# Six loads of sixteen partitions for each query and key stack, from a scratch laid out by features

## The chip, the cores and the metric

The kernel runs on one core of a Trainium2 chip. The metric is the device time of one execution in microseconds (us). Beside it stands one profiled execution, whose trace is read here.

## What is computed

A two-layer decoder on x of shape (8, 512, 256), float32, with 16 heads of 16 features. Three of its six parts are attentions, and only they matter here:

```python
q = silu(x @ Wq.T); k = silu(x @ Wk.T); v = silu(x @ Wv.T)      # first, causal, on layernorm(x)
scores = einsum(q / (|q| + eps), k / (|k| + eps)) * (|q| * q_scale) * (|k| * k_scale)
q, k, v = x @ Wq + bq, ctx @ Wk + bk, ctx @ Wv + bv             # second (masked) and third
out = softmax(q k^T [/ sqrt(16)]) v @ Wo [+ bo];  x = x + out
```

Between the second and the third lie a mixture of experts and a retention block, after the third a quantised linear layer.

## The kernel before

The phases run one after the other, each in a block of its own that all engines enter and leave together: `phase_start`, then for each attention `phase_project`, `phase_core` and an output phase.

`phase_start` (L148) issues on SP the loads of x (L168, 1 MB, and L169, 3 MB) and two copies of the bias columns into a DRAM scratch with their order turned, element by element (L171). Its block ends when SP has issued them.

`phase_project` loads the three weights (L281) and a small table: for the first attention the factors of the heads (L285, two loads), for the others the biases in four loads out of the columns scratch (L291) and the value bias (L292). PE, ACT and DVE wait for all of these together. ACT then copies the query and key weights with their columns permuted (L498), so that a row of the product is feature e of head h at partition e * 16 + h. PE transposes the normalised x (L351) and multiplies (L370); q and k are each split into three bfloat16 parts (high, middle, low: L471, L565, L476, L323) and stored by SP (L302), one DMA of 384 KB for each half of q and k, into `k.split`, laid out [batch, q or k, part, feature, head, token]. For k the parts stand in reverse order (`part_at`). In the first attention the norms of q and k are computed with a matrix `head_of` (L438), combined on DVE over 64 partitions (L548 to L554), and spread back by PE with `spreadT` (L381), made at the start from `spread` (L388, L503).

`phase_core` goes through 8 batches of 16 heads. A head's query and key are stacks of 96 partitions: six row groups of 16 features, which pair the parts of q with those of k so that one bfloat16 product (L965) gives the float32 accuracy wanted. The layout above makes the row groups of consecutive parts contiguous, so a stack is filled with three DMAs, of 48, 32 and 16 partitions (`REPS`), for q (L727) and for k (L732). A piece that lies together in DRAM is 8 heads x 512 tokens x 2 bytes = 8 KB in a half load, 4 KB in the quarter loads of the first batch.

What sets the order: SP issues the loads of batch n + 2 during batch n, the first half of the heads after half of its steps, the second half after all of them, then the values (L743). Between them SP moves, for each quad of four heads, the sums of the exponentials (L754), the kept reciprocals (L759), their spread over partitions (L766) and the result (L772). In the first batch of a core SP loads q and ACT loads k, by quarters. DVE takes the maximum of each row of the scores (L1149 masked or causal, L1152 otherwise); POOL splits it into parts (L874 to L880); PE turns them (L977); ACT copies them (L1100) and sends them by a DMA of its own into partitions 96 to 98 of the query stack (L1105, `core_maxrow`), 12 KB per quad. PE waits for that DMA before the first transposed product of the quad (L1004). POOL also multiplies by the spread reciprocals (L885).

```python
REPS = [(0, 3), (3, 2), (5, 1)]
pe.wait_ge(s_mrow[q % 2], nth * 32 + q // 2 * 16 + 16)      # the row of maxima, ahead of scores_t
if p == 2 and left == 2:
    sp.wait_ge(s_t[1], nth * STEPS + STEPS // 2)
    load_half(0, nth + 2, par)
```

Of the kernel before, what the change touches and what calls it, by code (L numbers as in the profile page):

```python
# [5 lines left out]
F32 = mybir.dt.float32  # L6
BF16 = mybir.dt.bfloat16
# [7 lines left out]
P = 128  # L15
# [12 lines left out]
REPS = [(0, 3), (3, 2), (5, 1)]  # L28


def part_at(s, part):

    return part if s == 0 else 2 - part
# [11 lines left out]
SEM_BASE, SEM_BANK = 99, 68  # L45
# [105 lines left out]
def phase_start(k, x_dram, columns):  # L151
# [9 lines left out]
    k.columns = {name: nc.dram_tensor(f"columns_{name}", [2, D], F32, kind="Internal").ap() for name in columns}  # L161
    k.columns_kept = k.ctx.enter_context(nc.semaphore("columns_kept", num=k.next_own_sem()))
# [60 lines left out]
NORMS = 64  # L223
# [13 lines left out]
def phase_project(k, tag, w, ctx_dram=None):  # L237
# [6 lines left out]
    with Phase(k, tag) as ph:  # L244

        ps = ph.banks()
        wq, wk, wv, wqe, wke = (ph.sb(x, [P, KC, D]) for x in ("wq", "wk", "wv", "wqe", "wke"))
        s_we = ph.sem("weights_by_feature")
# [7 lines left out]
        if own:  # L256
            square = [ph.sb(f"square{j}", [P, N]) for j in range(4)]

            root, ratio, factor = (ph.sb(x, [NORMS, N]) for x in ("root", "ratio", "factor"))
            head_of = ph.sb("head_of", [P, 32])  # L260
            spread = ph.sb("spread", [P, 2, P])
            spreadT = ph.sb("spreadT", [P, 2, P])
# [13 lines left out]
        w_all = 16 * (5 if own else 8)  # L276
        with nc.Block() as block:
            @block.sync
            def _(sp):
                for dst, src in ((wq, w["q"]), (wk, w["k"]), (wv, w["v"])):  # L280
                    sp.dma_start(dst[:, :, :], rows(src)).then_inc(s_w, 16)  # L281
                if own:
                    sp.wait_ge(s_same, 1)
                    for s in range(2):
                        sp.dma_start(small[32 * s:32 * s + H, 0:1], w["factors"].rearrange("(h e) (s g) -> s e g h", e=HD, s=2)[s, 0],  # L285
                                     allow_slow_non_contiguous=True).then_inc(s_w, 16)
                else:
                    sp.wait_ge(k.columns_kept, 16 * len(k.columns))
# [19 lines left out]
            def _(pool):  # L308
                ph.clear_others(pool)
                if own:  # L310

                    nc.gpsimd.memset(small[:, :], 0.0).then_inc(s_same, 1)
                    nc.gpsimd.memset(head_of[:, :], 0.0).then_inc(s_same, 1)
# [5 lines left out]
                def low(it, par):  # L319
                    for j, (s, m) in enumerate(QK4):  # L320
                        pool.wait_ge(s_rest[par], it * 4 + j + 1)
                        pool.wait_ge(s_mid[par], it * 4 + j + 1)
                        nc.gpsimd.tensor_tensor(parts[par][:, s, m, part_at(s, 2), :], rest[j][:, :], parts[par][:, s, m, part_at(s, 1), :],  # L323
# [17 lines left out]
            def _(pe):  # L341
# [22 lines left out]
                def products(j, it, par):  # L364
                    s, m = QK4[j]
                    src, ww = (xnT, wqe) if s == 0 else (xnT if own else cxT, wke)
# [7 lines left out]
                def spread_factors(j, it, par):  # L374
# [6 lines left out]
                    nc.tensor.matmul(ps[6 + j % 2][:, :], spreadT[0:NORMS, QK4[j][0], :], factor[:, :], start=True, stop=True).then_inc(s_bc[par], 1)  # L381
# [3 lines left out]
                if own:  # L385
                    pe.wait_ge(s_spread, 3)
                    for s in range(2):
                        last = nc.tensor.transpose(ps[7][:, s * P:(s + 1) * P], spread[:, s, :], k.ident[:, :])  # L388
# [3 lines left out]
                for it, par, b, first, left in pipelined(pe):  # L392
                    if own:
                        pe.wait_ge(s_spread, 5)
                    if first:
                        pe.wait_ge(s_we, 2 * KC)
# [35 lines left out]
                    if own:  # L432
# [4 lines left out]
                        for j, (s, m) in enumerate(QK4):  # L437
                            last = nc.tensor.matmul(ps[0][32 * s:32 * s + 32, :], head_of[:, :], square[j][:, :], start=(m == 0), stop=(m == 1))  # L438
# [6 lines left out]
            def _(act):  # L445
# [22 lines left out]
                def high(j, it, par):  # L468
                    act.wait_ge(s_sc[par] if own else s_ev[par], it * 4 + j + 1)
                    s, m = QK4[j]  # L470
                    nc.scalar.activation(parts[par][:, s, m, part_at(s, 0), :], qk[par][j][:, :], ACT.Copy).then_inc(s_hi[par], 1)  # L471

                def middle(j, it, par):
                    act.wait_ge(s_rest[par], it * 4 + j + 1)
                    s, m = QK4[j]
                    nc.scalar.activation(parts[par][:, s, m, part_at(s, 1), :], rest[j][:, :], ACT.Copy).then_inc(s_mid[par], 1)  # L476
# [19 lines left out]
                for dst, src in ((wqe, wq), (wke, wk)):  # L496
                    for c in range(KC):
                        nc.scalar.activation(dst[:, c, :].rearrange("p (e h) -> p e h", h=H), src[:, c, :].rearrange("p (h e) -> p e h", e=HD),  # L498
                                             ACT.Copy).then_inc(s_we, 1)
                copies_x(0, 0)  # L500
                if own:
                    act.wait_ge(s_spread, 4)
# [1635 lines left out]
```

## Time and profile before

| what | value |
|---|---|
| time, median of 3 runs | 2817.84 us (2811.43 to 2824.08) |
| the profiled execution's own time | 2826.22 us |
| its span, first to last instruction | 2824.5 us |
| mean granted TensorE clock | 0.899 |
| busy: PE, DVE, ACT, POOL | 2296.0, 1539.2, 1244.7, 740.6 us |
| DMA packets, bytes | 222552, 341.84 MB |

The shares are means over stages that differ much; what an edit is worth is read in its stage. In the rows below, a line of the timeline has the start, the duration, the engine, the source line, the operation with its tiles and their count, and in brackets the idle time before it with what ended it. SPq and ACTq are the DMA issues of SyncE and ScalarE.

### The profile page before, as it was taken

Reading aid. Unit: us, or ns where it says so; the run is one execution under the profiler, and the core shown is the slowest. Engines: PE = TensorE matmul, PEld = TensorE weight load, DVE = VectorE, ACT = ScalarE, POOL = GpSimd, SP = SyncE. Lnnn points to the kernel's source line nnn. Section 1 sums busy time; section 2 is a strip of 40 time slices with the busy share of each in tenths; the row PEclk is TensorE's granted clock in tenths of the full one; section 3 lists DMA queues with packets and bytes.
Section 4 is the critical chain, followed back from the end, with each engine's and each line's share of the span. In section 5 each row is a group of like instructions: output and inputs, shape, how many; then the busy total and the mean of one; then the engine's idle time right before and its main releaser. Section 6 shows DMA issues by size and latency. Waiting matters only on the chain. (4 is left out here: it accounts for less than half of the span.)

```text
span 2824.5 us, 44961 instructions
## 1 busy us (share of the span) xinstructions
PE 2296.0 (81%) x12452; PEld 1206.4 (43%) x12453; DVE 1539.2 (54%) x4210; ACT 1244.7 (44%) x1912; POOL 740.6 (26%) x898
## 2 busy tenths in 40 slices
PE   5968879848769999996809999489996789999834
PEld 2423434425513333331608999256664422222223
DVE  4756657615457776771620000246635578878557
ACT  3644546513626665663103333123324647767700
POOL 3541212212442222211440000354433511111122
PEclk9978999978969999998859999699998879999966
DMA  4457565423773554532555555210003765545222
GB/s 91 148 160 149 131 150 127 109 83 127 261 151 90 127 123 110 121 97 67 158 186 197 186 180 171 71 38 0 0 0 130 250 133 133 121 118 136 70 75 66
DMA packets 222552, 341.84 MB, mean 121 GB/s; under 512 B 44460, under 2 KB 144300, under 8 KB 214188
## 3 DMA queue, kind: packets, MB, share of 16 engines
q1 hardware_dynamic: 188700, 267.89, 35.5%
q10 hardware_dynamic: 30608, 63.58, 7.0%
q0 software_dynamic: 3072, 8.39, 0.9%
q8 instruction: 69, 1.13, 0.2%
q14 instruction: 103, 0.84, 0.1%
HBM read 226.03 MB, written 111.81 MB: 120 GB/s over the span
## 5 line engine op out<-in xcount | busy, mean ns | idle before, releaser
L1085 ACT ACTIVATE core_probs<-core_t 128x1024 f32<-128x1024 f32 (+3 forms) x768 | 684.5, 915 | 439.0 <-PE core_t L1007 190.8
L965 PE MATMUL core_s<-core_ks,core_qs 96*128 96x512 bf16 (+3 forms) x1536 | 513.9, 374 | 113.0 <-DMA core_ks<-qk_split 60.6
L1004 PE MATMUL core_t<-core_qs,core_ks 99*128 99x512 bf16 (+3 forms) x1536 | 485.0, 361 | 32.3 <-DMA core_qs<-core_maxrow 31.0
L1149 DVE CUSTOM_DVE_ANT_0 core_scratch<-core_s,core_add_q 128x512 f32<-128x512 f32 x512 | 341.6, 690 | 159.9 <-PE core_s L965 136.3
L965 PEld LDWEIGHTS core_s<-core_ks,core_qs 96*128 96x128 bf16 x1536 | 147.1, 99 | 545.1 <-DVE core_rowmax L1149 240.2
L991 PE MATMUL core_o<-core_probs,core_vs 128*32 128x512 f32 (+3 forms) x3072 | 372.5, 557 | 1.0 <-ACT core_probs L1085 0.9
L1152 DVE TENSOR_REDUCE core_rowmax<-core_s 128x1 f32<-128x512 f32 x512 | 324.8, 682 | 71.7 <-PE core_s L965 64.7
L1149 DVE CUSTOM_DVE_ANT_0 core_scratch<-core_s,core_ahead_q 128x128 f32<-128x128 f32 (+3 forms) x512 | 236.5, 487 | 119.4 <-PE core_s L965 102.4
L874 POOL CAST core_maxpart<-core_rowmax 128x16 bf16<-128x16 f32 x96 | 18.9, 196 | 903.7 <-issue 392.8
L1004 PEld LDWEIGHTS core_t<-core_qs,core_ks 99*128 99x128 bf16 x1536 | 147.8, 99 | 162.3 <-issue 40.0
L1007 PE MATMUL core_t<-core_one_k,core_neg_ident 128*128 128x512 bf16 x512 | 196.0, 383 | 0.0
L1665 DVE TENSOR_TENSOR moe_y<-moe_bank,moe_b 128x256 f32<-128x256 f32 x39 | 16.6, 424 | 323.7 <-PE moe_bank L1606 323.7
L885 POOL TENSOR_TENSOR core_turned<-core_turned,core_over 128x512 f32<-128x512 f32 x96 | 121.8, 1271 | 150.6 <-DMA core_over<-attn_recips 146.8
L323 POOL TENSOR_TENSOR proj_parts<-proj_rest,proj_parts 128x512 bf16<-128x512 f32 x96 | 121.7, 1295 | 111.1 <-ACT proj_parts L476 110.6
L1594 PE MATMUL moe_bank<-moe_xT,moe_w1t 128*128 128x128 f32 x1248 | 147.7, 277 | 2.9 <-DMA moe_w1t<-in_moe_w 2.4
L1594 PEld LDWEIGHTS moe_bank<-moe_xT,moe_w1t 128*128 128x128 f32 x1248 | 147.0, 194 | 5.6 <-issue 3.1
L1606 PE MATMUL moe_bank<-expert_w,moe_hidT 128*128 x624 | 141.0, 379 | 0.0
L1632 ACT ACTIVATE moe_xT<-moe_bank 128x256 f32<-128x256 f32 x39 | 14.9, 383 | 242.6 <-PE moe_bank L1583 242.6
L1606 PEld LDWEIGHTS moe_bank<-expert_w,moe_hidT 128*128 128x128 f32 x624 | 115.6, 190 | 14.1
L991 PEld LDWEIGHTS core_o<-core_probs,core_vs 128*32 128x32 f32 x3072 | 61.0, 108 | 138.1 <-issue 76.7
L1790 PE MATMUL ret_bank<-ret_w,ret_g 128*128 128x256 f32 x512 | 115.4, 384 | 0.8 <-ACT ret_g L1838 0.8
L565 DVE TENSOR_TENSOR proj_rest<-proj_qk,proj_parts 128x512 f32<-128x512 f32 x96 | 79.6, 845 | 63.2 <-ACT proj_parts L471 59.1
(223 smaller groups left out, 3206.2 us busy)
## 6 DMA issues: line engine op xcount, KB each, us to landing
moe_w1t<-in_moe_w ACTq DMA_DIRECT2D x39, 1024.0 KB, 4.9
qk_split<-proj_parts SPq DMA_DIRECT2D x96, 384.0 KB, 2.7
v_heads<-proj_v SPq DMA_DIRECT2D x24, 1024.0 KB, 5.0
core_vs<-v_heads SPq DMA_DIRECT2D x24, 1024.0 KB, 11.1
core_over<-attn_recips SPq DMA_DIRECT2D x96, 256.0 KB
attn_turned<-core_turned SPq DMA_DIRECT2D x96, 256.0 KB, 7.4
core_qs<-qk_split SPq DMA_DIRECT2D x42, 384.0 KB, 5.5
core_ks<-qk_split SPq DMA_DIRECT2D x42, 384.0 KB, 8.5
```

What stands on the lines that cost most here:

```text
L323: nc.gpsimd.tensor_tensor(parts[par][:, s, m, part_at(s, 2), :], rest[j][:, :], parts[par][:, s, m, part_at(s, 1), :], ALU.subtract).then_ ...
L885: nc.gpsimd.tensor_tensor(turned[pb][q][:, :], turned[pb][q][:, :], over[q % 2][:, :], ALU.mult).then_inc(s_norm, 1)
L965: nc.tensor.matmul(s_bank[slot_of(u) % RING_BANKS][:, 0:n], qs[par][0:SROWS, h, i * P:(i + 1) * P], ks[par][0:SROWS, h, 0:n], start=True, ...
L991: last = nc.tensor.matmul(o_bank[j * VW:(j + 1) * VW, c0:N], vs[par][:, kt, (4 * q + j) * VW:(4 * q + j + 1) * VW], probs[s % 2][:, j, c0: ...
L1004: last = nc.tensor.matmul(out, ks[par][0:MROWS, h, kt * P:(kt + 1) * P], qs[par][0:MROWS, h, c0:N], start=True, stop=not masked)
L1007: last = nc.tensor.matmul(out, neg_ident[:, :], one_k[par][:, kt, :], start=False, stop=True)
L1085: nc.scalar.activation(probs[s % 2][:, 2 * pair:2 * pair + 2, c0:N], t_bank[pair][:, :, c0:N], ACT.Exp, scale=scale).then_inc(s_exp[pair], 1)
L1149: nc.vector.tensor_tensor_reduce(out=scratch[slot_of(u) % RING_BANKS][:, 0:n], in0=bank[:, 0:n], in1=add, scale=1.0, scalar=-3.0e38, op0=A ...
L1152: nc.vector.reduce_max(out, bank[:, 0:n], AX.X).then_inc(s_max, 1)
L1594: last = nc.tensor.matmul(ps[1 + 2 * par + half][:, f * P:(f + 1) * P], w1t[par][:, c, at:at + P], xT[par][:, c, :], start=(c == 0), stop= ...
L1606: last = nc.tensor.matmul(ps[5 + par][:, 0:D], hidT[par][:, c, :], k.w2[:, ds(e, 1), c, :], start=(c == 0), stop=(c == FC - 1))
L1790: last = nc.tensor.matmul(ps[6 + i // 2][:, (i % 2) * D:(i % 2 + 1) * D], g[:, f, i * P:(i + 1) * P], w2[:, f, :], start=(f == 0), stop=(f ...
```

## The change

The scratch `k.split` is laid out [batch, q or k, part, head * 16 + feature, token], as the products come without a permutation of the weights. The permuting copies, the columns scratch and the reversed parts of k go. Each row group of a stack becomes a load of its own, of 16 partitions, whose pieces in DRAM are 1 KB (one head's feature, 512 tokens). A half load is six loads of q and six of k, issued in turns, q's from row group 0 on, k's from row group 3 on.

```diff
-REPS = [(0, 3), (3, 2), (5, 1)]
+Q_REPS = [(0, 0), (1, 0), (2, 0), (3, 1), (4, 1), (5, 2)]
+K_REPS = [(0, 0), (1, 1), (2, 2), (3, 0), (4, 1), (5, 0)]
+K_ORDER = K_REPS[3:] + K_REPS[:3]
...
-            for name, src in columns.items():
-                sp.dma_start(k.columns[name].rearrange("s (g p) -> (s g) p", p=P), src.rearrange("p j -> j p"), allow_slow_non_contiguous=True
-                             ).then_inc(k.columns_kept, 16)
...
                 if own:
-                    sp.wait_ge(s_same, 1)
-                    for s in range(2):
-                        sp.dma_start(small[32 * s:32 * s + H, 0:1], w["factors"].rearrange("(h e) (s g) -> s e g h", e=HD, s=2)[s, 0],
-                                     allow_slow_non_contiguous=True).then_inc(s_w, 16)
+                    sp.dma_start(small[:, :], w["factors"]).then_inc(s_w, 16)
                 else:
-                    sp.wait_ge(k.columns_kept, 16 * len(k.columns))
-                    for j, (s, m) in enumerate(QK4):
-                        src = k.columns[tag][s].rearrange("(h e) -> e h", e=HD)[m * (HD // 2):(m + 1) * (HD // 2), :]
-                        sp.dma_start(small[:, j:j + 1], src, allow_slow_non_contiguous=True).then_inc(s_w, 16)
+                    sp.dma_start(small[:, :], w["bqk"]).then_inc(s_w, 16)
...
-                        sp.dma_start(k.split[ds(b, 1), s, :, m * (HD // 2):(m + 1) * (HD // 2), :, :].rearrange("b c e h t -> (e h) (b c) t"),
+                        sp.dma_start(k.split[ds(b, 1), s, :, m * P:(m + 1) * P, :].rearrange("b c p t -> p (b c) t"),
                                      parts[par][:, s, m, :, :]).then_inc(s_st[par], 16)
...
-                    nc.tensor.matmul(ps[6 + j % 2][:, :], spreadT[0:NORMS, QK4[j][0], :], factor[:, :], start=True, stop=True).then_inc(s_bc[par], 1)
+                    nc.tensor.matmul(ps[6 + j % 2][:, :], spreadT[:, j, :], factor[:, :], start=True, stop=True).then_inc(s_bc[par], 1)
...
-                for dst, src in ((wqe, wq), (wke, wk)):
-                    for c in range(KC):
-                        nc.scalar.activation(dst[:, c, :].rearrange("p (e h) -> p e h", h=H), src[:, c, :].rearrange("p (h e) -> p e h", e=HD),
-                                             ACT.Copy).then_inc(s_we, 1)
...
-                    nc.vector.scalar_tensor_tensor(out=factor[:, :], in0=ratio[:, :], scalar=small[0:NORMS, 0:1], in1=root[:, :], op0=ALU.mult, op1=ALU.mult).then_inc(s_fac[par], 1)
+                    nc.vector.tensor_tensor(factor[:, :], ratio[:, :], root[:, :], ALU.mult).then_inc(s_fac[par], 1)
...
-        def load_q(eng, b, par, h0, h1, done):
-            for r, n in REPS:
-                src = k.split[ds(b, 1), 0, 0:n, :, h0:h1, :].rearrange("b c e h t -> (b c e) (h t)")
-                eng.dma_start(qs[par][r * HD:(r + n) * HD, h0:h1, :].rearrange("e h t -> e (h t)"), src).then_inc(done, 16)
...
+        def stack_loads(eng, b, par, h0, h1, reps, s, dst, done):
+            for r, part in reps:
+                src = k.split[ds(b, 1), s, part, h0 * HD:h1 * HD, :].rearrange("b (h e) t -> e (b h) t", e=HD)
+                eng.dma_start(dst[par][r * HD:(r + 1) * HD, h0:h1, :], src).then_inc(done, 16)
...
                 def load_half(half, b, par):
-                    load_q(sp, b, par, half * 8, half * 8 + 8, s_ld[half][par])
-                    load_k(sp, b, par, half * 8, half * 8 + 8, s_ld[half][par])
+                    for q_rep, k_rep in zip(Q_REPS, K_ORDER):
+                        stack_loads(sp, b, par, half * 8, half * 8 + 8, [q_rep], 0, qs, s_ld[half][par])
+                        stack_loads(sp, b, par, half * 8, half * 8 + 8, [k_rep], 1, ks, s_ld[half][par])
```

In the first attention the norm work runs over 128 partitions instead of 64: `root`, `ratio` and `factor` are [128, 512], `spread` and `spreadT` [128, 4, 128] (four transposes on PE and one copy of 512 columns on ACT at the phase's start, instead of two and 256), the factors of the heads are folded into `spread` by four DVE operations that wait for `small`, and `head_of` is made by POOL alone.

## Rows read from the trace of the kernel before

**Rows 1.** Windows by stage: busy us (count) of PE, PEld, DVE, ACT, POOL; PEclk, DMA share, GB/s
```profile
0.00:15.80 15.80, 0.00 (x0) 0.01 (x1) 0.02 (x1) 0.02 (x1) 0.73 (x7) 1.00 0.84 266
...
200.00:606.00 406.00, 320.96 (x2688) 146.96 (x2688) 246.33 (x1057) 203.44 (x321) 79.07 (x169) 0.89 0.55 127
...
2254.00:2697.00 443.00, 397.70 (x2176) 114.24 (x2176) 331.78 (x545) 286.45 (x321) 77.18 (x163) 0.92 0.49 117
```

**Rows 2.** Timeline of the start
```profile
1.33 0.56 SPq L169 DMA_DIRECT2D x_res<-in_x  x1
1.94 13.19 SPq L171 DMA_DIRECT2D columns_proj<-in_bqk  x2
...
33.87 1.97 PE L351 MATMUL proj_bank<-ident,proj_xn 128*128 128x128 f32 x8 [33.87 <-DMA proj_small<-in_factors]
...
36.00 1.06 ACT L451 ACTIVATE proj_xnT<-proj_bank 128x512 f32<-128x512 f32 x2
```

**Rows 3.** Waits over the whole span: us in total, times, longest us
```profile
PE core_t L1004 <- DMA core_qs<-core_maxrow: 31.0, 9, 6.5
```

**Rows 4.** DMA issues: count, KB each, median us from issue to landing
```profile
qk_split<-proj_parts SPq DMA_DIRECT2D x96, 384.0 KB, 2.7
...
x_res<-in_x SPq DMA_DIRECT2D x1, 3072.0 KB, 14.1
```

**Rows 5.** Timeline of the start of the second projection
```profile
654.64 2.75 SPq L291 DMA_DIRECT2D proj_small<-columns_proj  x4
...
662.90 1.97 PE L351 MATMUL proj_bank<-ident,proj_xn 128*128 128x128 f32 x8 [10.90 <-DMA proj_bv<-in_bv]
```

**Rows 6.** Groups by line: count, busy us, mean ns, idle time before and what ended it
```profile
L558 DVE TENSOR_TENSOR proj_qk<-proj_qk,proj_bank 128x512 f32<-128x512 f32 x32 | 21.4, 680 | 14.9 <-PE proj_bank L381 14.9
...
L554 DVE SCALAR_TENSOR_TENSOR proj_factor<-proj_ratio,proj_small,proj_root 64x512 f32<-64x512 f32 x8 | 8.4, 1056 | 0.7
```

**Rows 7.** Timeline of SP: a half load of the third core, without much beside it
```profile
2336.73 1.25 SPq L727 DMA_DIRECT2D core_qs<-qk_split  x3
2338.02 1.35 SPq L732 DMA_DIRECT2D core_ks<-qk_split  x3
```

**Rows 8.** DMA issues of the same half load, in narrow windows one after the other
```profile
core_qs<-qk_split SPq DMA_DIRECT2D x1, 384.0 KB, 4.6
...
core_qs<-qk_split SPq DMA_DIRECT2D x1, 256.0 KB, 5.2
core_qs<-qk_split SPq DMA_DIRECT2D x1, 128.0 KB, 5.9
...
core_ks<-qk_split SPq DMA_DIRECT2D x1, 384.0 KB, 7.6
...
core_ks<-qk_split SPq DMA_DIRECT2D x1, 256.0 KB, 8.2
core_ks<-qk_split SPq DMA_DIRECT2D x1, 128.0 KB, 8.5
```

**Rows 9.** Timelines of SP, ACT, PE, POOL around a batch's end; a PE wait in the third core
```profile
311.64 1.28 SPq L727 DMA_DIRECT2D core_qs<-qk_split  x3
312.96 1.36 SPq L732 DMA_DIRECT2D core_ks<-qk_split  x3
...
316.74 0.76 ACTq L1105 DMA_DIRECT2D core_qs<-core_maxrow  x1
...
326.43 0.61 PE L1004 MATMUL core_t<-core_qs,core_ks 99*128 99x512 bf16 x1 [3.33 <-DMA core_qs<-core_maxrow]
...
332.26 1.28 POOL L885 TENSOR_TENSOR core_turned<-core_turned,core_over 128x512 f32<-128x512 f32 x1 [6.95 <-DMA core_over<-attn_recips]
339.06 0.20 POOL L874 CAST core_maxpart<-core_rowmax 128x16 bf16<-128x16 f32 x1 [5.52 <-DVE core_rowmax L1149]
...
2445.90 0.60 PE L1004 MATMUL core_t<-core_qs,core_ks 99*128 99x512 bf16 x2 [0.61 <-DMA core_qs<-core_maxrow]
```

**Rows 10.** Windows of two batches of the first core, from one row of maxima to another
```profile
274.80:316.70 41.90, 37.68 (x339) 17.77 (x337) 30.23 (x133) 25.02 (x41) 7.08 (x19) 1.00 0.63 137
316.70:361.90 45.20, 39.36 (x339) 18.42 (x338) 30.66 (x133) 25.43 (x42) 8.35 (x20) 0.96 0.65 147
```

More of the change, by code:

```diff
@@ L148, in before, with phase_start @@
     return (pair[0], it * each + each) if par else (pair[1], it * each)
-def phase_start(k, x_dram, columns):
+def phase_start(k, x_dram):
     nc = k.nc
@@ L257, in phase_project @@
             square = [ph.sb(f"square{j}", [P, N]) for j in range(4)]
-            root, ratio, factor = (ph.sb(x, [NORMS, N]) for x in ("root", "ratio", "factor"))
+            root, ratio, factor = (ph.sb(x, [P, N]) for x in ("root", "ratio", "factor"))
             head_of = ph.sb("head_of", [P, 32])
-            spread = ph.sb("spread", [P, 2, P])
-            spreadT = ph.sb("spreadT", [P, 2, P])
+            spread = ph.sb("spread", [P, 4, P])
+            spreadT = ph.sb("spreadT", [P, 4, P])
             s_sq, s_n2, s_rt = ph.pair("square"), ph.pair("norm2"), ph.pair("root")
@@ L275, in phase_project @@
         s_st = ph.pair("stored")
-        w_all = 16 * (5 if own else 8)
+        w_all = 16 * (4 if own else 5)
         with nc.Block() as block:
@@ L322, in low @@
                         pool.wait_ge(s_mid[par], it * 4 + j + 1)
-                        nc.gpsimd.tensor_tensor(parts[par][:, s, m, part_at(s, 2), :], rest[j][:, :], parts[par][:, s, m, part_at(s, 1), :],
+                        nc.gpsimd.tensor_tensor(parts[par][:, s, m, 2, :], rest[j][:, :], parts[par][:, s, m, 1, :],
                                                 ALU.subtract).then_inc(s_lo[par], 1)
@@ L365, in products @@
                     s, m = QK4[j]
-                    src, ww = (xnT, wqe) if s == 0 else (xnT if own else cxT, wke)
+                    src, ww = (xnT, wq) if s == 0 else (xnT if own else cxT, wk)
                     pe.wait_ge(*before(s_ev, it, par, 4))
@@ L385, in _ @@
                 if own:
-                    pe.wait_ge(s_spread, 3)
-                    for s in range(2):
-                        last = nc.tensor.transpose(ps[7][:, s * P:(s + 1) * P], spread[:, s, :], k.ident[:, :])
+                    pe.wait_ge(s_spread, 5)
+                    for j in range(4):
+                        last = nc.tensor.transpose(ps[7][:, j * P:(j + 1) * P], spread[:, j, :], k.ident[:, :])
                     last.then_inc(s_spread, 1)
@@ L436, in _ @@
                         pe.wait_ge(s_sq[par], it * 4 + 4)
-                        for j, (s, m) in enumerate(QK4):
-                            last = nc.tensor.matmul(ps[0][32 * s:32 * s + 32, :], head_of[:, :], square[j][:, :], start=(m == 0), stop=(m == 1))
+                        for j in range(4):
+                            last = nc.tensor.matmul(ps[0][32 * j:32 * j + 32, :], head_of[:, :], square[j][:, :], start=True, stop=True)
                         last.then_inc(s_n2[par], 1)
@@ L475, in middle @@
                     s, m = QK4[j]
-                    nc.scalar.activation(parts[par][:, s, m, part_at(s, 1), :], rest[j][:, :], ACT.Copy).then_inc(s_mid[par], 1)
+                    nc.scalar.activation(parts[par][:, s, m, 1, :], rest[j][:, :], ACT.Copy).then_inc(s_mid[par], 1)
                 def split(it, par, outs):
@@ L564, in rests @@
                     s, m = QK4[j]
-                    nc.vector.tensor_tensor(rest[j][:, :], qk[par][j][:, :], parts[par][:, s, m, part_at(s, 0), :], ALU.subtract).then_inc(s_rest[par], 1)
+                    nc.vector.tensor_tensor(rest[j][:, :], qk[par][j][:, :], parts[par][:, s, m, 0, :], ALU.subtract).then_inc(s_rest[par], 1)
                 def back(it, par):
@@ L589, in _ @@
                         dve.wait_ge(s_spread, 1)
-                        dve.wait_ge(s_same, 2)
-                        nc.vector.tensor_reduce(head_of[:, 0:H], k.ident[:, :].rearrange("p (e h) -> p h e", h=H), AX.X, ALU.add).then_inc(s_same, 1)
                         dve.wait_ge(s_same, 3)
-                        for s in range(2):
-                            nc.vector.tensor_copy(spread[:, s, 32 * s:32 * s + 32], head_of[:, :]).then_inc(s_spread, 1)
+                        dve.wait_ge(s_w, w_all)
+                        for j in range(4):
+                            nc.vector.tensor_scalar(spread[:, j, 32 * j:32 * j + 32], head_of[:, :], small[:, j:j + 1], None,
+                                                    ALU.mult).then_inc(s_spread, 1)
                 dve.wait_ge(s_w, w_all)
```

49 lines of the change are left out of this document (21 added, 28 removed).

## The prediction

> **What bounds the kernel now.** I read the stretches by stage first [rows 1]. The time is spread: the first 15.8 us do next to nothing, the three attention cores hold some 1,400 us, and in the cores PE is the busiest engine (321 of 406 us in the first, 398 of 443 us in the third), with DMA at about half. So two things can move the end: work ahead of the first matmul, and whatever stops PE inside a core. The timeline of the start [rows 2] shows SP busy for 13.19 us with the two column copies of L171, to 15.1 us, with the weights only behind them, and PE's first transposes at 33.87 us, released by the landing of `small`. The waits [rows 3] then show what stops PE on DMA inside the cores: L1004 waits for the row of maxima (`core_maxrow` into `core_qs`), 31.0 us in 9 waits that the view gives to PE, the longest 6.5 us. The other waits of the cores (DVE's maxima) do not touch what is edited.
>
> **Start.** The change drops the column copies, so SP's block ends near 2 us and the weights are issued behind the x loads, whose larger one lands at 1.33 + 14.1 = 15.4 us [rows 2, 4]. Behind it come 768 KB of weights at about the 266 GB/s of that stretch [rows 1]: 2.9 us, and a landing of about 1 us: PE starts near 19.4 instead of 33.9 us, 14.5 us less. The bounds are 11 us (weights as slow as now once issued) and 16 us. DVE's statistics need only the first quarter of x, which lands ahead of the rest, and are done by then. Four transposes of `spread` and a copy of 512 columns replace two and 256: +0.7 us. The four ACT copies that permuted the weights cost nothing now: xnT is copied at 36.00 us, right after PE's transposes end [rows 2]; their removal brings nothing. Start: -13.8 us.
>
> **The later projections.** Four small loads hold SP for 2.75 us ahead of `bv`, which releases PE at 662.90 us [rows 5]. One load replaces them, so `bv` is issued 2.2 us sooner, but 1.8 MB of weights and context are under way beside it: between 0 and 2.2 us each, I take 1.1, twice: -2.2 us. In the first projection, the factor is a tensor_tensor instead of a three-operand one: 1056 ns against 680 ns for such an op from PSUM [rows 6], 8 times 0.38 us is 3 us at most, half of it on PE's path: -1.5 us. The square sums, the products and the stores keep their counts and sizes: 0. Sum outside the cores: **-17.5 us**.
>
> **The stack loads.** A half load is now six DMAs (384, 256, 128 KB for q, then for k) and becomes twelve of 128 KB, in 1 KB pieces instead of 8 KB. On SP a DMA takes some 0.43 us [rows 7], so its issue grows from 2.6 to about 5.3 us; behind it stand the moves of sums and reciprocals of the next quad. How long do the transfers take? Issue times (three to a line, evenly apart) plus landings of one quiet half load [rows 7, 8] give ends at 2341.3, 2342.4, 2343.5, 2345.6, 2346.7 and 2347.4: the steps are 1.1 us for 256 KB, 1.1 for 128 KB, 2.1 for 384 KB, 1.1 for 256 KB and 0.7 to 0.8 for 128 KB. So sixteen partitions take as long as thirty-two; a load of 48 partitions takes twice that. The piece size is not what costs: stores in 1 KB pieces over 128 partitions land 384 KB in 2.7 us altogether [rows 4]. Taking the first 384 KB as 2.1 us leaves 2.5 us of latency, and the six sum to 8.2 us: 10.7 us. Twelve loads of 128 KB at 0.75 us are 9.0 us, at 1.1 us 13.2 us; lower than either is 12 times the issue, 5.2 us, if neighbours overlap fully. The nearest row is the 128 KB load itself; I take the mean of its two readings, 0.93 us: 11.1 us, **2.9 us more per half load**. The rotation keeps a q load and the k load next to it in different row groups, which may give some of it back.
> The trace's steps look like a limit by partitions. The Trainium skill (SBUF — State Buffer, Door 1: the DMA port swizzle) says the same: partitions 0 to 15 reach 4 of 16 ports and measured 104 GB/s, 0 to 63 reach 8. By its figure a 128 KB load is an estimated 1.26 us, and the twelve 15.1 us; here 128 KB took 0.75 to 1.1 us. The same page says that transfers to different halves of the partitions still serialize (+6%), which speaks against a gain by rotation.
>
> **Where longer loads bite.** Not on PE's wait for the stacks: they are loaded a batch ahead. But ACT's row of maxima goes through the same engines. In the first core it is issued at 316.74 us, five microseconds into the second half load (issued 311.64 to 314.3 us), and PE, which wants it at 323.1 us, goes on only at 326.43 us, 3.33 us late [rows 9]. The batch with that stall takes 45.2 us, the one before 41.9 us [rows 10]: the stall is paid in full. I assume that the row lands when the loads ahead of it have, so it moves one for one with the half load. First core: six batches load a successor, 6 x 2.9 = 17 us. Its other half load ends just as another row of maxima flies, with about no slack shown: between 0 and 2.9 us, I take 1.2 each, 7 us. Third core: one batch shows 0.61 us of wait [rows 9], so its slack is just used up there; others show none: 2.0 each, 12 us. Second core: the trace shows no such wait there after the first batch: 0. The three core starts: PE waits there too (6.5 us is the longest [rows 3]), and each queue issues six instead of three DMAs a quarter: 5 us for the row, 3 us for the first quarter. POOL: the spread reciprocals let it go on at 332.26 us, and the maxima it needs next come at 339.06 us [rows 9], 5.5 us of slack against about 3: 0; DVE's sums wait behind the loads too, and the view shows it waiting for them only at the cores' ends, where no stack is loaded. Cores: **+44 us**.
>
> **Sum.** +44 - 17.5 is +27 us on the profiled run's 2826.2 us (its span of 2824.5 and 1.7 around it): 2853 us. The median of the runs shown is 8.4 us lower, so the forecast is 2845 us.
>
> **Rivals.**
> 1. *The loads do not lengthen the wait for the row of maxima.* Neighbouring loads overlap, as their groups differ, or the ACT row slips in between small pieces sooner than between 8 KB ones. For it: both q and k quarters in flight at a start share the engines, and the 12 issues would allow 5.2 us. Against: the steps of [rows 7, 8]. It gives +3 - 17.5: 2803 us, and 2785 us if over half of PE's 31 us goes too. This is the other sign: it decides when a half load lands within about 11 us of its first issue. Chance 0.26.
> 2. *Slack absorbs most.* Only the first core's batch ends pay (17 us): 2818 us, no change. For it: rows 9 show the wait just beginning in the third core. Chance 0.24.
> 3. *Strict serving at 1.1 us or worse.* Half loads take 5 us more: 6 x 5 and 6 x 3 in the first core, 6 x 4.5 in the third, 12 and 3 at the starts, 90 us, less 17.5: 2890 us. With loads at 2 x 15.7 us of a 42 us batch, the sums queue behind them as well. The skill's port figure would lie here. Chance 0.12.
> The forecast's own case (2832 to 2875 us) has 0.38. That the change does not do what it says is no likely case: the twelve DMAs and the missing copies are plain in the diff.
>
> **Chances.** A measurement of this kernel can tell about 0.5% (14 us) from no change. Slower takes the forecast and rival 3, 0.50; within 0.5% is rival 2 with the near edge, 0.24; faster is rival 1, 0.26. The range runs from rival 1 without its extra (a little below) to just short of rival 3: 2795 to 2882 us.
>
> **What would show it.** PE's first transposes near 19 us. A half load whose last landing is 13 to 14 us after its first issue. L1004's waits for the row of maxima above 31 us, near 6 us at the batch ends of the first core and 2 to 3 us in the third. I am wrong if half loads land within 11 us, if those waits vanish, or if the first matmul does not move.

## The result, and the profile after

The changed kernel takes 2885.58 us (median; 2884.27 to 2905.64) against 2818.88 us for the kernel before on the same chip: ratio 1.0255, 95% interval 1.022 to 1.029. The forecast was 2845 us, the range ended at 2882 us. The profiled execution took 2884.27 us (span 2882.5, before 2824.5), so the traces have 58.0 us to explain.

The start did what it should, and a little more. The timeline of the start, after:

```profile
2.29 7.54 SPq L271 DMA_DIRECT2D proj_wq<-in_wq  x1
...
18.09 1.97 PE L340 MATMUL proj_bank<-ident,proj_xn 128*128 128x128 f32 x8 [18.09 <-DMA proj_small<-in_factors]
...
20.14 1.28 ACT L438 ACT_TABLE_LOAD   x1 [19.98 <-PE proj_bank L340]
...
23.06 1.22 PE L359 MATMUL proj_bank<-proj_xnT,proj_wq 128*128 128x512 f32 x1 [2.14 <-ACT proj_spreadT L486]
```

And two lines of the kernel before:

```profile
15.87 1.28 ACT L498 ACT_TABLE_LOAD   x1 [15.71 <-PEq L164]
...
37.39 2.93 PE L370 MATMUL proj_bank<-proj_xnT,proj_wqe 128*128 128x512 f32 x3 [1.13 <-ACT proj_spreadT L503]
```

SP issues the weights at 2.29 us instead of behind the column copies, and PE's first transposes come at 18.09 us against 33.87 us [rows 2]. The first products come at 23.06 us against 37.39 us: 14.3 us sooner, so 1.5 us of the 15.8 us is given back. The permuting copies used to bring ACT's table load (1.28 us) on early, at 15.87 us; without them it stands between PE's transposes and the copy of xnT, which starts 3.3 us behind the first transpose instead of 2.1 us. That is 1.2 us of the 1.5; the rest is the copy of `spreadT`, which is twice as wide.

The loss is in the cores. Windows of the three cores after, each from its first row of maxima to its last (columns as in rows 1):

```profile
199.63:590.58 390.95, 321.63 (x2550) 145.85 (x2550) 234.40 (x1013) 196.18 (x305) 66.68 (x153) 0.87 0.71 118
827.39:1311.65 484.26, 471.00 (x2502) 159.11 (x2548) 336.69 (x1013) 283.65 (x304) 117.03 (x167) 0.98 0.58 110
2295.35:2721.29 425.94, 382.95 (x2063) 110.62 (x2062) 316.81 (x521) 272.48 (x305) 66.33 (x153) 0.92 0.64 107
```

And the same stretches of the kernel before, which rows 1 cut at other points:

```profile
218.52:568.80 350.28, 301.73 (x2550) 140.03 (x2550) 233.07 (x1013) 193.42 (x305) 66.56 (x153) 0.93 0.57 130
810.43:1292.06 481.63, 472.85 (x2548) 158.79 (x2548) 336.23 (x1013) 283.36 (x304) 117.06 (x167) 0.98 0.44 107
2275.74:2660.90 385.16, 370.49 (x2063) 108.93 (x2062) 315.41 (x521) 271.44 (x305) 66.14 (x153) 0.96 0.49 117
```

(The counts of PE's products in the second core differ because the trace lacks some of the records.) The first core is 40.7 us longer, the second 2.6, the third 40.8: 84.1 us. Everything outside gives 26.1 us back: 18.9 ahead of the first core's first row of maxima, 4.8 between the first and the second core, nothing between the second and the third, 2.4 behind the last. 84.1 - 26.1 is the 58.0 us.

Read the first core's two lines against each other. PE runs the same 2550 products, yet is busy 19.9 us longer, and the granted clock fell from 0.93 to 0.87; the other 20.8 us are idle time. So here a wait of PE is paid about twice; in the third core, with 28.3 us more of idle time and 12.5 us of longer products, about one and a half times. What it waits for (the view of waits, whole span):

```profile
POOL core_turned L864 <- DMA core_over<-attn_recips: 261.3, 41, 11.3
...
PE core_t L983 <- DMA core_qs<-core_maxrow: 72.1, 20, 8.0
```

The row of maxima: 72.1 us in 20 waits, after 31.0 us in 9 [rows 3]. One such wait in the third core shows the whole mechanism (timeline, all engines, 2467 to 2485 us):

```profile
2467.17 0.36 SPq L710 DMA_DIRECT2D core_qs<-qk_split  x1
...
2472.33 0.73 ACTq L1084 DMA_DIRECT2D core_qs<-core_maxrow  x1
...
2478.16 0.60 PE L983 MATMUL core_t<-core_qs,core_ks 99*128 99x512 bf16 x2
...
2483.27 1.03 PE L983 MATMUL core_t<-core_qs,core_ks 99*128 99x512 bf16 x2 [2.98 <-DMA core_qs<-core_maxrow]
```

SP issues the twelve loads from 2467.17 to 2472.9 us. ACT sends the row at 2472.33 us, among the last of them, and PE can go on only at 2483.27 us. The last load, issued at 2472.56 us, lands 11.6 us after its issue (DMA issues in a narrow window around it):

```profile
core_ks<-qk_split SPq DMA_DIRECT2D x1, 128.0 KB, 11.6
```

That is at 2484.2 us, 17.0 us after the first issue. PE's pair of products took 0.60 us before the wait and takes 1.03 us after it. Windows ahead of the row's issue, up to the end of the wait, behind it, and later:

```profile
2448.00:2472.00 24.00, 24.00 (x141) 7.29 (x139) 20.93 (x35) 18.38 (x22) 3.05 (x10) 1.00 0.77 120
2472.00:2483.00 11.00, 8.29 (x48) 2.27 (x45) 8.02 (x14) 6.07 (x7) 2.10 (x5) 1.00 1.11 158
2483.00:2491.00 8.00, 7.73 (x27) 2.15 (x27) 2.77 (x5) 4.01 (x5) 0.80 (x1) 0.57 0.48 162
2491.00:2503.00 12.00, 11.75 (x69) 3.46 (x68) 10.39 (x18) 8.81 (x11) 2.54 (x6) 1.00 0.15 46
```

PE has been busy without a gap at a granted clock of 1.00 (2.4 GHz), stands still for 2.98 us, and comes back at half of that (1.2 GHz) for some 7 us; 0.57 is the mean of the third window's 8 us. From this row of maxima to the next 17.9 us go by (2472.33 to 2490.22); between the two rows ahead it was 11.7 us (2460.65 to 2472.33). A wait of 3.0 us cost 6.2 us.

In the first core most of the new waits stand in another place, behind the first half load of a batch (issued from 290.38 us on; its last load, issued at 295.84 us, lands 14.0 us later, at 309.8 us):

```profile
299.43 0.73 ACTq L1084 DMA_DIRECT2D core_qs<-core_maxrow  x1
...
310.18 0.61 PE L983 MATMUL core_t<-core_qs,core_ks 99*128 99x512 bf16 x1 [4.39 <-DMA core_qs<-core_maxrow]
```

In the kernel before PE did not wait for this row. Behind the second half load, where the kernel before waited 3.33 us in this batch [rows 9], it now waits 1.35 us.

### The profile page after: what moved, and what is told of

The parts are those of the page before. It is cut to its first block and busy times, and to the rows that moved or that the text cites. A ratio compares the mean times of both kernels' runs of the same rounds, so it can differ in the third digit from the quotient of the medians.

```text
span 2882.5 us, 45413 instructions
## 1 busy us (share of the span) xinstructions
PE 2315.8 (80%) x12406; PEld 1212.9 (42%) x12455; DVE 1538.9 (53%) x4211; ACT 1242.1 (43%) x1900; POOL 741.5 (26%) x899
## 5 line engine op out<-in xcount | busy, mean ns | idle before, releaser
L944 PE MATMUL core_s<-core_ks,core_qs 96*128 96x512 bf16 (+3 forms) x1536 | 523.1, 380 | 114.9 <-DMA core_ks<-qk_split 60.2
L983 PE MATMUL core_t<-core_qs,core_ks 99*128 99x512 bf16 (+3 forms) x1536 | 497.8, 369 | 79.8 <-DMA core_qs<-core_maxrow 72.1
L970 PE MATMUL core_o<-core_probs,core_vs 128*32 128x512 f32 (+3 forms) x3072 | 381.4, 570 | 1.0 <-ACT core_probs L1064 0.9
L864 POOL TENSOR_TENSOR core_turned<-core_turned,core_over 128x512 f32<-128x512 f32 x96 | 121.7, 1270 | 290.9 <-DMA core_over<-attn_recips 261.3
L986 PE MATMUL core_t<-core_one_k,core_neg_ident 128*128 128x512 bf16 x464 | 177.8, 383 | 0.0
## 6 DMA issues: line engine op xcount, KB each, us to landing
core_vs<-v_heads SPq DMA_DIRECT2D x24, 1024.0 KB, 13.5
```

Source lines behind the costliest of these rows:

```text
L864: nc.gpsimd.tensor_tensor(turned[pb][q][:, :], turned[pb][q][:, :], over[q % 2][:, :], ALU.mult).then_inc(s_norm, 1)
L944: nc.tensor.matmul(s_bank[slot_of(u) % RING_BANKS][:, 0:n], qs[par][0:SROWS, h, i * P:(i + 1) * P], ks[par][0:SROWS, h, 0:n], start=True, ...
L970: last = nc.tensor.matmul(o_bank[j * VW:(j + 1) * VW, c0:N], vs[par][:, kt, (4 * q + j) * VW:(4 * q + j + 1) * VW], probs[s % 2][:, j, c0: ...
L983: last = nc.tensor.matmul(out, ks[par][0:MROWS, h, kt * P:(kt + 1) * P], qs[par][0:MROWS, h, c0:N], start=True, stop=not masked)
L986: last = nc.tensor.matmul(out, neg_ident[:, :], one_k[par][:, kt, :], start=False, stop=True)
```

## The experiments

A "half load" below is the time from the first issue to the last landing of the loads of a half, the median of twelve in the third core, read from narrow windows of the DMA view; a core's length runs from its first row of maxima to its last. In this measure the kernel before has 11.4 us (10.7 to 14.7) and the changed one 17.6 us (14.5 to 20.6). Ratios are to the kernel before, on the same chip (its medians there are 2818.88 to 2824.93 us). For the changed kernel, one of whose runs took 2905.64 us, the two medians by themselves give 1.0237. In all of them but the filled one, PE's products are those of the kernel that was edited.

| kernel | ratio (95%) | time, us | half load, us | first core, us |
|---|---|---|---|---|
| before | 1 | 2818.88 | 11.4 | 350.3 |
| after | 1.0255 (1.022 to 1.029) | 2885.58 | 17.6 | 391.0 |
| start only | 0.992 (0.989 to 0.995) | 2801.68 | | 346.5 |
| narrow, 8 KB | 1.032 (1.029 to 1.035) | 2916.17 | 18.2 | 395.0 |
| wide, 1 KB | 1.000 (0.999 to 1.001) | 2822.91 | 12.1 | 346.3 |
| unrotated | 1.0485 (1.047 to 1.051) | 2960.93 | 23.4 | 421.4 |
| twelve wide | 0.986 (0.984 to 0.988) | 2781.23 | 10.0 | 319.4 |
| start, held | 0.993 (0.991 to 0.994) | 2802.13 | | 355.7 |
| spaced | 1.014 (1.012 to 1.016) | 2862.06 | 17.5 | 382.6 |
| same ports | 1.060 (1.058 to 1.062) | 2992.05 | 24.4 | 440.8 |
| start and twelve wide | 0.977 (0.976 to 0.979) | 2763.60 | 10.2 | 318.6 |
| filled | 1.022 (1.020 to 1.024) | 2890.26 | | 390.6 |
| spaced, held | 1.007 (1.004 to 1.009) | 2847.37 | | 386.6 |
| twelve, by ranges | 0.989 (0.987 to 0.991) | 2793.14 | 11.1 | 331.3 |

**The start alone.** The kernel before, with the biases and factors brought into the order of the products ahead of the launch:

```diff
-                    for j, (s, m) in enumerate(QK4):
-                        src = k.columns[tag][s].rearrange("(h e) -> e h", e=HD)[m * (HD // 2):(m + 1) * (HD // 2), :]
-                        sp.dma_start(small[:, j:j + 1], src, allow_slow_non_contiguous=True).then_inc(s_w, 16)
+                    sp.dma_start(small[:, :], w["bqk"]).then_inc(s_w, 16)
...
+    by_part = lambda v: v.reshape(H, HD).T.ravel()
...
+        "bqk1": by_feature(np.concatenate([by_part(i["L0_xattn_bq"]), by_part(i["L0_xattn_bk"])])),
```

> The kernel before with the start of the change alone: no column copies, the biases and factors come from the host already in the order of the products (transposes and repeats only), one small load per projection. Theory (the cores pay for the loads, the start gives about 17 to 19 us): 2800 us, PE's first transposes near 18 us, the cores as before. Rival (the gain of the start is given back at a later wait): 2812 us or more.

2801.68 us; PE's first transposes at 18.02 us, first products at 21.54 us. The theory holds. The permuting copies stay here and cost nothing on the way. So the rest of the change costs some 90 us (94 by the ratios, 89 by the medians).

**What makes a load long.** First the partitions alone: twelve loads, pieces as before.

```diff
-REPS = [(0, 3), (3, 2), (5, 1)]
+Q_ROWS = [(0, 0), (1, 1), (2, 2), (3, 0), (4, 1), (5, 0)]
+K_ROWS = [(0, 0), (1, 1), (2, 2), (3, 1), (4, 2), (5, 2)]
...
+                src = k.split[ds(b, 1), s, at, :, h0:h1, :].rearrange("b e h t -> (b e) (h t)")
```

> The kernel before with each stack of a half filled by six loads of 16 partitions, q's six and then k's six, pieces still 8 KB. Theory A (a load of 16 partitions is served in 1.1 us or more, whatever its pieces, so a half load takes 15 to 17 us instead of 10.7): the cores 70 to 90 us longer, 2890 to 2905 us. Rival B (the pieces of 1 KB are what costs): 2815 to 2825 us. Rival C (twelve issues and the queue behind them cost): as A here, told apart by the next run of twelve wide loads.

Then the pieces alone:

```diff
-                src = k.split[ds(b, 1), 0, 0:n, :, h0:h1, :].rearrange("b c e h t -> (b c e) (h t)")
...
+                src = k.split[ds(b, 1), 0, 0:n, :, h0:h1, :].rearrange("b c e h t -> (b c e) h t")
...
-        k.split = scratch("qk_split", [B, 2, 3, HD, H, N], BF16)
+        k.split = scratch("qk_split", [B, 2, 3, HD, H, N + 32], BF16)[:, :, :, :, :, 0:N]
```

> The kernel before with its loads of 48, 32 and 16 partitions, but each head's row in the scratch padded by 64 bytes, so that the pieces are 1 KB. Theory A: half loads of some 11 us, 2815 to 2830 us. Rival B: half loads of 15 us or more, 2880 us or more.

Then the number of issues alone, each wide load cut into two of four heads:

```diff
-            for r, n in REPS:
+            for r, n, h0, h1 in [(r, n, a, a + (h1 - h0) // 2) for a in (h0, (h0 + h1) // 2) for r, n in REPS]:
```

> The kernel before with its loads of 48, 32 and 16 partitions cut by heads instead of by partitions: twelve loads a half, each of four heads, so twelve issues and queue entries, but the wide loads' partitions. Theory A (the sixteen partitions of a load set its duration): half loads of 10 to 13 us and 2815 to 2840 us. Rival C (twelve issues and the queue behind them cost): about what the narrow loads with 8 KB pieces gave, 2900 us or more.

Narrow loads give 2916.17 us, above the 2905 expected; with the 22 us of the start taken off they would be within 10 us of the changed kernel's time. Pieces of 1 KB cost nothing that can be measured. Twelve issues do not cost either: the wide loads cut in two beat the kernel before by 40 us, which neither theory had expected. Windows of the first and third core, and PE's waits for the row in the first core:

```profile
220.95:540.33 319.38, 290.63 (x2550) 136.99 (x2550) 232.02 (x1013) 192.11 (x305) 66.27 (x153) 0.97 0.53 141
...
2241.36:2619.47 378.11, 368.99 (x2063) 108.85 (x2062) 315.07 (x521) 271.50 (x305) 66.14 (x153) 0.97 0.46 118
```

```profile
PE core_t L1004 <- DMA core_qs<-core_maxrow: 3.7, 1, 3.7
```

One wait is left, at the core's start. PE's busy time falls by 11.1 us against before for the same products, its idle time by 19.8 us. So the kernel before lost some 31 us of its first core to these waits and the clock behind them (16.3 us of the idle time is the row, 4.6 us DVE's maxima). The narrowness of the loads is the cause of the change's loss; piece size and number are not. (Pieces of 1 KB were tried alone in wide loads; that they cost nothing in narrow ones follows only from the narrow loads with 8 KB pieces being as slow.)

**Which loads get in each other's way.** The changed kernel with k's row groups unrotated, and in two other orders of the same twelve loads:

```diff
-K_ORDER = K_REPS[3:] + K_REPS[:3]
+K_ORDER = K_REPS
```

> The changed kernel with k's row groups in the same order as q's, so that the two loads next to each other go to the same sixteen partitions' numbers. If neighbours in different row groups overlap (the rotation works): 20 us or more slower than the changed kernel's 2886 us, half loads over 18 us. If loads are served one after the other whatever their groups: 2880 to 2892 us.

```diff
+ORDER = [(s, r) for s in (0, 1) for r in (0, 1, 4, 2, 3, 5)]
...
-                    for q_rep, k_rep in zip(Q_REPS, K_ORDER):
...
+                    for s, r in ORDER:
+                        stack_loads(sp, b, par, half * 8, half * 8 + 8, [(Q_REPS, K_REPS)[s][r]], s, (qs, ks)[s], s_ld[half][par])
```

> The changed kernel, its half loads in another order: q's row groups 0, 1, 4, 2, 3, 5 and then k's in the same order. If row groups 0 and 2, and 1 and 3, share what serves them while 4 and 5 have their own (as the Trainium skill, SBUF — State Buffer, Door 1, has it: partitions 32 apart stay on the same ports), neighbours never collide in this order: half loads of 10 to 14 us, 2820 to 2865 us. If each load of sixteen partitions takes its time whatever stands beside it: 2880 us or more, as the changed kernel.

The third order only replaces the list, by (q or k, row group): q0, q2, k0, k2, q1, q3, k1, k3, q4, k4, q5, k5.

> The changed kernel with its half loads in the order q0, q2, k0, k2, q1, q3, k1, k3, q4, k4, q5, k5. If partitions 32 apart share what serves them, neighbours collide as in the unrotated order although their partitions differ: about 2940 to 2970 us. If only loads into the same partitions collide (no two neighbours but the last four do here): about 2880 to 2910 us.

Unrotated: 2960.93 us, half loads 23.4 us. So the rotation is worth 6 us per half load and some 65 to 70 us of the whole. The order in which neighbours have different partitions (but for the last four loads), which stand 32 apart, is as bad or worse: 2992.05 us and 24.4 us. So loads 32 partitions apart collide much as those into the same partitions do. One rival is left: in this order two loads into the same partitions stand only one load apart, and no run tried that distance by itself. The spaced order is the best of the four in time, within the expected 2820 to 2865 us, but not in its half loads: 17.5 us, as long as the rotated ones and well above the 10 to 14 us expected. Spacing does not undo narrowness, and by what it saves some 20 to 30 us of time against the rotation is shown only in part: PE waits 20.0 instead of 26.7 us for the row in the third core.

The order matters mainly in company. The first two half loads of the third core, with no move of 256 KB or more issued just ahead of them, take 14.5 and 14.9 us rotated, 13.3 and 14.2 spaced, 15.3 and 15.0 unrotated, 16.0 and 15.6 in the last order. The other ten, with the spread reciprocals and the results (256 KB each) and the values (1 MB) beside them, take 16.7 to 20.6, 15.9 to 20.4, 21.9 to 29.0 and 23.8 to 29.4 us. Why other moves magnify the difference is open.

The Trainium skill's page SBUF — State Buffer (Door 1) says that partitions 32 apart stay on the same port. The spaced order and the last one bear it out, but for the rival above. The section "Can I just issue two DMAs to hit both halves?" of that page of the Trainium skill says that two transfers, at partitions 0 and 64, serialize (+6%). These runs differ: the same twelve loads take a median of 17.5 or 24.4 us by their order alone, though among the undisturbed half loads the difference is only 1.4 to 2.7 us.

**Why twelve wide loads are faster than six.** The same cut, but both parts of one range next to each other:

```diff
-            for r, n, h0, h1 in [(r, n, a, a + (h1 - h0) // 2) for a in (h0, (h0 + h1) // 2) for r, n in REPS]:
+            for r, n, h0, h1 in [(r, n, a, a + (h1 - h0) // 2) for r, n in REPS for a in (h0, (h0 + h1) // 2)]:
```

> The twelve wide loads of the kernel before with its halves of heads in another order: both halves of the 48 partitions first, then both of the 32, then both of the 16, for q and then for k. Theory E (a load overlaps its neighbour where that one goes to other partitions, and this is what made twelve wide loads faster than six): most of the gain goes, half loads of 9 to 10 us again, 2800 to 2825 us. Rival F (smaller transfers are served faster by themselves, or the row of maxima passes smaller ones sooner): 2775 to 2790 us as with the other order.

2793.14 us, between the two: by the ratios the order is worth some 9 us, the cut by itself 30 us. Both theories have a part. The order shortens the half loads (11.1 to 10.0 us). The cut by itself hardly does (11.4 us, 10.7 to 14.7, before; 11.1 us, 10.7 to 14.5, here), yet PE waits only 8.7 us for the row in the first core instead of 20.0 us. So the row seems to get past smaller transfers sooner; by what way is open.

**Is it the wait for the row?** SP holds each half load until the row that PE wants next has landed, in the kernel with the start alone:

```diff
+                            wait_apart(ph, sp, s_mrow[1], nth * 32 + 32)
                             load_half(0, nth + 2, par)
...
+                        wait_apart(ph, sp, s_mrow[1], nth * 32 + 48)
                         load_half(1, nth + 2, par)
```

> The kernel with only the start of the change, and in it SP holds each half load back until the row of maxima that PE will want next has landed. Theory A (PE loses time in the cores of before because the row of maxima lies behind a half load, and half as much again through the lower clock after the wait): PE's waits for the row of maxima only at the cores' starts, the first core 15 to 25 us shorter, 2775 to 2790 us. Rival D (the wait is there whatever lies ahead, or what SP issues behind the held load is then late): 2800 us or more.

2802.13 us, no gain: a miss. PE's waits in the first core, with the start alone:

```profile
PE core_t L992 <- DMA core_qs<-core_maxrow: 14.4, 6, 5.7
PE core_s L965 <- POOL core_maxpart L868: 2.7, 9, 0.8
```

and with the loads held:

```profile
PE core_s L967 <- POOL core_maxpart L870: 20.9, 17, 4.3
PE core_t L994 <- DMA core_qs<-core_maxrow: 8.6, 3, 7.8
```

The waits for the row go (7.8 of the 8.6 us are the core's start), and 18 us more for POOL's parts of the maxima come in their place. SP's queue is in order: behind the held load stand the moves of the reciprocals. One such place (timeline of POOL and PE, loads held):

```profile
327.71 1.26 POOL L875 TENSOR_TENSOR core_turned<-core_turned,core_over 128x512 f32<-128x512 f32 x1 [12.29 <-DMA core_over<-attn_recips]
...
330.20 0.38 PE L967 MATMUL core_s<-core_ident,core_maxpart 128*12 128x128 bf16 x4 [4.28 <-POOL core_maxpart L870]
```

POOL waits 12.29 us for the spread reciprocals, splits the maxima behind that, and PE stands still for them. In this core POOL waits 75.5 us for the spread (21.4 us with the start alone). The first core is 9 us longer; in the second and third core holding gives 4 and 7 us. In the spaced kernel:

> The changed kernel in the spaced order (2862 us), each half load held back on SP until the row of maxima that PE wants next has landed. Theory (the wait for the row is what stretches the cores): its waits in quads 1 and 3 vanish, the second half of the load meets the next row 12 us later, some 2830 to 2850 us. Rival (as when the wide loads were held: the reciprocals behind the held load come late to POOL and PE waits there instead): 2855 us or more, with the waits for the row short and those for POOL's parts long.

2847.37 us, by the ratios 20 us better than spaced alone. The time is the theory's, but only part of the way is. In the third core PE's waits for the row fell from 20.0 to 6.6 us, those for POOL's parts rose from 0.6 to 10.5 us, and the core is 14.4 us shorter. In the first, 31.9 of 37.5 us of them remain, PE waits 16.9 instead of 2.0 us for POOL's parts, as the rival said, and the core is 3.9 us longer.

**The clock.** Twelve products more ahead of the wait, in quads 1 and 3 of the first and third core:

```diff
                             q = s // TB
+                            if q % 2 and mask is None:
+                                pe.wait_ge(s_exp[0], nth * STEPS + s)
+                                for _ in range(12):
+                                    nc.tensor.matmul(t_bank[0][:, 0, :], ks[par][0:SROWS, 4 * q, 0:P], qs[par][0:SROWS, 4 * q, :], start=True, stop=True)
                             pe.wait_ge(s_mrow[q % 2], nth * 32 + q // 2 * 16 + 16)
```

> The changed kernel, in whose first and third core PE runs twelve more products (96 rows, 512 columns, bf16) into a bank that is free at that point, before it waits for the row of maxima of quads 1 and 3. The output does not change. Theory (the granted clock falls because PE stands still in the wait, and this costs about as much again as the wait): PE stays at the full clock through most of these waits, the time lost to the lower clock in the first core falls from 36 to 20 to 27 us, and the products' 2.6 us are paid only where no wait was: 2875 to 2910 us. Rival (the clock falls at these points whatever PE does, by its load over a longer time): the clock loss stays at 36 us or grows, 2900 to 2940 us.

2890.26 us, within the theory's 2875 to 2910 us and below the rival's 2900 to 2940 us; the clock tells them apart more plainly. The window of the first core, and its waits:

```profile
199.15:589.76 390.61, 341.30 (x2730) 156.92 (x2730) 236.60 (x1013) 193.73 (x305) 66.60 (x153) 0.94 0.70 117
```

```profile
PE core_t L983 <- DMA core_qs<-core_maxrow: 21.1, 9, 7.1
```

PE does 180 products more in a core of the same length. Summed over windows of 4 us, PE's busy time times what the clock lacked is 16.8 us before, 36.2 us after, and 15.5 us here (20 to 27 us were expected). So the added products are worth 40.4 us at the full clock (341.3 less 15.5, against 321.6 less 36.2): 20 us of it took the place of idle time, and the other half the clock gave back, at 0.94 instead of 0.87. So the clock falls where PE stands still, and a PE that is kept busy through the wait keeps most of it.

**A version that beats both.** The start and the twelve wide loads together:

> The start of the change together with the twelve wide loads cut by heads, in the kernel before. The two edits lie in different stretches, so the theory (start 20 us, loads 40 us, nothing shared) gives 2821 - 20 - 40 = 2761 us, 2755 to 2768. Rival (one gives back what the other brings, the queue of SP at a core's start above all): 2775 us or more.

2763.60 us, ratio 0.977 (0.976 to 0.979): the two add up, as expected. It is 4.7% under the changed kernel by the ratios (0.9774 by 1.0255), 4.2% by the two medians.

## Why the prediction was wrong

**Start: right, a little small.** -13.8 and -1.5 us were forecast; -14.3 us came at the first product and -18.9 us at the first core's first row, so 4.6 us and not 1.5 in the rest of the first projection. PE began at 18.09 us (19.4 forecast). That the permuting copies' removal costs nothing missed the table load: 1.2 us on the way to the first product. The kernel with the start alone, which keeps the copies, has its first products at 21.54 us.

**Later projections.** -2.2 us forecast; the stretches outside the cores behind the first give -7.2 us. How much of it is the small load and how much the cores' ends was not separated.

**The stack loads: the mechanism right, the term too small.** Forecast: 2.9 us more, 13.6 us instead of 10.7. The undisturbed half loads take 14.5 and 14.9 us; less the forecast's 2.5 us of latency that is 1.0 us a load, between its two readings (0.75 and 1.1 us) and near their mean of 0.93. By the port figure of the Trainium skill (SBUF — State Buffer, Door 1) the same sum gives an estimated 17.6 us. The undisturbed loads are below it. Those with the values' load and the moves of other quads beside them take 16.7 to 20.6 us, and the median of all is 6.2 us longer than before. The forecast took one quiet half load for all of them. It also read a time for each load; the six loads of a half signal one semaphore, so the view can only give their landings in the order of issue, and only the last one is firm.

**The wait for the row: the sum right, partly by luck.** PE waits 41.1 us more for it, and 44 us were forecast for the cores. But the half loads are 6.2 us longer and not 2.9, so one for one the waits would have grown by far more; for half loads 5 us longer rival 3 has 90 us. And in the first core they are not where the forecast had most of them. Behind the second half loads, given +17 us, they fell from 13.5 to 9.7 us. Behind the first half loads, given +7 us, 15.2 us are new (one more wait of 3.6 us at the same place is given to nothing in the view). The third core's batches have +17.3 us (12 forecast), the cores' starts +12.4 us (8 forecast), 1.8 us of it in the second core, whose batches have none.

**The step that failed: "the stall is paid in full", one for one.** It put the clock at nothing: it gave PE's longer products after a wait no term. The cores grew by 84.1 us, not by the 41.1 us of waits. In the first core, of 40.7 us, 19.9 are longer products at a lower clock, in the third 12.5 of 40.8 (the rest there: 20.3 for the row, 7.9 for DVE's maxima). Rows 10 had it already: of the 3.3 us between the two batches, PE's busy time took 1.7 for the same 339 products, at a clock of 0.96 instead of 1.00. The forecast read that line as waiting alone. With the clock's 32 us the sum would have been near 2877 us. In the profiled runs the cores came out 40.1 us over the forecast (84.1 against 44), 32 us of it the clock, and outside them 8.6 us more was gained than forecast (26.1 against 17.5). The remaining 9 us or so of the miss of 40.6 us lie in the runs compared: the forecast took off 8.4 us because the profiled run before was that much over the median, and the changed kernel's profiled run is 1.3 us under its own.

**The rivals.** The outcome lies where rival 3 put it (2890 us), but only in part for its reason. Half loads are longer by its 5 us and more, yet not because each load is served strictly by itself (the order would not matter then); most of it comes in company with other moves. Its price left the clock out too and took a larger wait instead, so that its number is partly luck as well. Rival 1 had one true thing in it: neighbours do overlap, as the orders show. But that makes the changed kernel 6 us a half load better than without the rotation, not better than before. Rival 2 (slack absorbs most) has little for it: the batches of the third core, where PE waited 0.6 us before, have 17.3 us more.

**POOL: 0 held, with less to spare.** Its waits for the spread reciprocals rose from 146.8 to 261.3 us and PE's waits for POOL's parts in the first core did not rise (2.7 to 2.0 us). In the first core POOL's waits for the spread rose from 37.1 to 86.3 us, more than in the held kernel (75.5 us), where PE did wait for POOL: what counts is where such a wait falls, not their sum.

## What to carry to other kernels

Price a wait of the busiest engine from two windows around one that exists, with the busy time for the same number of instructions, not from the idle time: here each microsecond of TensorE's idle time cost about two in the first core and one and a half in the third. Look at what a long transfer shares its way with (a 12 KB row behind 1.5 MB of loads that nobody needs for another batch), and at which partitions neighbouring loads go to: few loads of many partitions, cut along the other dimension so that neighbours differ, beat both one large load per range and many narrow ones here. Before you hold a transfer back, read what stands behind it in its queue.

## What the runs showed of the hardware that was not expected

- A wait of TensorE of 2.98 us was followed by about 7 us at half the clock, after 24 us of unbroken work at full clock; twelve products in place of the wait kept most of it up (0.94 instead of 0.87 over the core).
- Loads into partitions 32 apart, next to each other, go with half loads as long as loads into the same ones do: 24.4 and 23.4 us, against 17.5 us where neighbours are spaced. Without other large moves beside them the same orders take 15.6 to 16.0, 15.0 to 15.3 and 13.3 to 14.2 us.
- Cutting each wide load into two, into the same partitions and next to each other, left a half load as it was (11.1 against 11.4 us) and yet took 30 us off the whole (2793 against 2823.66 us): PE waited 8.7 us for the row of maxima in the first core instead of 20.0.
- 1 KB pieces instead of 8 KB, in the same wide loads: ratio 1.000 (0.999 to 1.001).
